# Two attention stages with MoE layers between: the layer normalisation's last step moves from DVE to ACT

### What does this kernel compute?

```python
def _layernorm(x, axis=-1, eps=1e-05):
    m = jnp.mean(x, axis=axis, keepdims=True)
    v = jnp.var(x, axis=axis, keepdims=True)
    return (x - m) / jnp.sqrt(v + eps)
...
    x = L0_attn_a_x
    x = x + _L0_attn_a_ref(_layernorm(x, axis=-1), ...)   # 8 heads, 2 KV heads, latent of 32
    x = x + _L0_ffn_ref(_layernorm(x, axis=-1), ...)      # 8 experts, top 2 by a router
    x = x + _L0_attn_b_ref(_layernorm(x, axis=-1), ...)   # 2 heads of 64, rotary
    x = x + _L0_ffn_ref(_layernorm(x, axis=-1), ...)
```

### Which lines change?

ACT applies the normalisation, and DVE computes one more value per row.

DVE computed (x - mean) * rstd for each tile. Now DVE computes shift = -mean * rstd once after the statistics, and ACT computes Identity(rstd * x + shift) tile by tile, at the same places of ORDER. The copies of dest into the last column of rows stay on DVE. DVE waits for ACT's normalisations before it overwrites the statistics.

```diff
@@ norm_stats
                 do(ins)
+            dve.scalar_tensor_tensor(out=s["shift"][:, cols], in0=mean, scalar=-1.0, in1=s["rstd"][:, cols], op0=ALU.mult,
+                                     op1=ALU.mult).then_inc(s["known"], 1)
@@ act_body
+                    def normalise(slot, out, tiles, done):
+                        for t in range(TPB):
+                            col = slot * TPB + t
+                            ins = act.activation(out(t), flat(x[:, bass.ds(tiles + t, 1), :]), ACT.Identity,
+                                                 bias=ln["shift"][:, col:col + 1], scale=ln["rstd"][:, col:col + 1])
+                        ins.then_inc(done, 1)
+
                     for s in order(part):
                         what, h = s
-                        if what == "prep" and h == 0:
+                        if what == "norm":
+                            m = n + h
+                            act.wait_ge(ln["known"], b + 2 + h)
+                            if h == 1:
+                                act.wait_ge(m_full, full + at[("prep", 0)][0] + 1)
+                            normalise(0, lambda t: xn[:, t, :], m * TPB, xn_ready)
+                        elif what == "r_norm":
+                            act.wait_ge(ln["known"], b + 3)
+                            act.wait_ge(rows_free, r + 1)
+                            normalise(1, lambda t: rows[:, 0, t, 0:D], r * TPB, r_normed)
+                        elif what == "prep" and h == 0:
@@ dve_body
-                    def normalise(slot, out, tiles, done):
-                        for t in range(TPB):
-                            col = slot * TPB + t
-                            ins = dve.tensor_scalar(out(t), flat(x[:, bass.ds(tiles + t, 1), :]), ln["mean"][:, col:col + 1],
-                                                    ln["rstd"][:, col:col + 1], ALU.subtract, ALU.mult)
-                        ins.then_inc(done, 1)
-
@@ dve_body, stats
+                            wait(dve, xn_ready, min(n + h, BATCH))
+                            wait(dve, r_normed, r if h else 0)
                             norm_stats(dve, ln, groups, chain(dve, ln_step, LN_LINKS * (b + 1 + h)))
-                        elif what == "norm":
-                            m = n + h
-                            if h == 1:
-                                dve.wait_ge(m_full, full + at[("prep", 0)][0] + 1)
-                            normalise(0, lambda t: xn[:, t, :], m * TPB, xn_ready)
@@ dve_body, r_norm
                                 dve.tensor_copy(rows[:, k, :, D].bitcast(I32), dest[:, k, bass.ds(r * TPB, TPB)])
-                            normalise(1, lambda t: rows[:, 0, t, 0:D], r * TPB, r_normed)
```

More of the change, by code:

```diff
@@ L208, in norm_scratch @@
             return dict(st=T("ln_st", [P, W, 6]), t=T("ln_t", [P, 4, W]), i=T("ln_i", [P, 2, W], I32),
-                        mean=T("ln_mean", [P, W]), rstd=T("ln_rstd", [P, W]))
+                        mean=T("ln_mean", [P, W]), rstd=T("ln_rstd", [P, W]), shift=T("ln_shift", [P, W]))
         def attention(kind):
@@ L937, in attention @@
                 set_up = N("set_up")
+                ln["known"] = N("ln_known")
                 n_i, n_t, n_c, one = T("n_i", [1, 2, E], I32), T("n_t", [1, 2, E]), T("n_c", [1, 2, E]), T("one", [1, E])
```

### What does the profiler show before the change?

One profiled execution on the slowest core, in us unless ns is written; L12 is line 12 of the kernel. 1 busy time (PEld: TensorE's weight loads), 2 busy tenths in 40 slices (PEclk: granted clock), 3 DMA queues, 4 the chain that ended last, 5 costly groups with the idle time before them and its releaser, 6 DMA issues. The chain is left out here.

```text
span 1385.4 us, 21217 instructions
## 1 busy us (share of the span) xinstructions
PE 1047.1 (76%) x5850; PEld 753.9 (54%) x5850; DVE 799.4 (58%) x2543; ACT 447.6 (32%) x1009; POOL 422.5 (30%) x530
## 2 busy tenths in 40 slices
PE   1777887887878626999993577788887319999990
PEld 1444554454545215999993344444555218999980
DVE  2654564654735353666664656666656536666655
ACT  0042332333333303555551122222112105555540
POOL 1032424424334321333331123244433222333330
PEclk9698787777877757999997697777666659999995
DMA  4233133131230011111112222222122011111116
GB/s 119 65 81 75 33 73 79 36 81 50 54 83 25 15 33 30 47 45 46 45 48 66 61 61 71 67 72 59 38 61 61 17 39 40 46 46 47 47 33 182
DMA packets 84653, 78.80 MB, mean 57 GB/s; under 512 B 17747, under 2 KB 62306, under 8 KB 84544
## 3 DMA queue, kind: packets, MB, share of 16 engines
q1 hardware_dynamic: 71680, 58.49, 17.6%
q0 software_dynamic: 8640, 16.87, 3.7%
q10 hardware_dynamic: 4224, 2.10, 0.5%
HBM read 28.57 MB, written 21.05 MB: 36 GB/s over the span
## 5 line engine op out<-in xcount | busy, mean ns | idle before, releaser
L1143 POOL DMA_INDIRECT by_token<-sb_y_out,sb_to_row x142 | 139.5, 982 | 311.8 <-DVE sb_y_out L1135 303.1
L1120 DVE TENSOR_TENSOR sb_h_lo<-ps_eh,sb_h_hi 128x512 fp32r<-128x512 f32 x142 | 98.3, 692 | 50.8 <-ACT sb_h_hi L1103 50.6
L544 PE MATMUL ps_ya<-sb_prob_a,sb_v_a 128*32 128x256 f32 (+3 forms) x512 | 99.3, 541 | 18.3 <-POOL sb_prob_a L821 18.3
L1126 DVE SCALAR_TENSOR_TENSOR sb_h<-ps_eg,sb_up 128x512 f32<-128x512 f32 x142 | 98.2, 692 | 24.6 <-PE ps_eg L1082 6.8
L544 PE MATMUL ps_ya<-sb_prob_a,sb_ones_c_a 128*32 128x256 f32 (+3 forms) x512 | 99.3, 541 | 0.0
L821 POOL TENSOR_SCALAR_AFFINE_SELECT sb_prob_a<-sb_prob_a 128x256 f32<-128x256 f32 x128 | 49.0, 407 | 162.1 <-ACT sb_prob_a L611 162.0
L863 POOL DMA_INDIRECT gathered<-sb_rows_b,sb_at_row_b x64 | 64.0, 999 | 109.6 <-DVEq L804 92.5
L1070 PE MATMUL ps_eh<-sb_ident,sb_h 128*128 128x128 f32 x568 | 93.4, 287 | 2.6 <-DVE sb_h L1126 2.6
L1089 PEld LDWEIGHTS ps_ey<-sb_w_down,sb_h_hi 128*128 128x128 f32 x568 | 87.2, 189 | 14.5 <-issue 3.3
L1089 PE MATMUL ps_ey<-sb_w_down,sb_h_hi 128*128 x568 | 91.7, 284 | 2.7 <-DVE sb_y_out L1135 2.7
L1103 ACT CAST sb_h_hi<-ps_eh 128x512 fp32r<-128x512 f32 x142 | 83.3, 587 | 23.4 <-PE ps_eh L1070 6.4
(11 more groups left out here) (312 smaller groups left out, 2587.7 us busy)
## 6 DMA issues: line engine op xcount, KB each, us to landing
sb_xg<-gathered SPq DMA_DIRECT2D x142, 64.5 KB, 1.9
sb_q_stack_a<-sb_q_hi_a SPq DMA_DIRECT2D x64, 128.0 KB, 2.4
sb_w_raw_a<-in_w_ffn SPq DMA_DIRECT2D x24, 256.0 KB, 2.7
sb_q_stack_a<-sb_q_lo_a SPq DMA_DIRECT2D x32, 128.0 KB, 2.4
sb_parts_b<-by_token SPq DMA_DIRECT2D x16, 256.0 KB, 3.4
sb_q_stack_b<-sb_q_hi_b SPq DMA_DIRECT2D x32, 128.0 KB, 2.3
sb_q_stack_b<-sb_q_lo_b SPq DMA_DIRECT2D x32, 128.0 KB, 2.4
sb_parts_out<-by_token SPq DMA_DIRECT2D x16, 256.0 KB, 4.8
```

The lines of the kernel that those rows point to most:

```text
L544: mm = pe.matmul(ps_y[y0:y0 + (DV if A else YM), kt * P:SEQ], left, w_h, start=(kt == 0), stop=(kt == TPB - 1), skip_group_check=True)
L1120: dve.tensor_tensor(h_lo[:, k, :], ps_h[:], h_hi[:, k, :].bitcast(F32), ALU.subtract).then_inc(hl_done, 1)
L1126: dve.scalar_tensor_tensor(out=h[:, k, :], in0=ps_g[k][:], scalar=0.0, in1=up[:, k, :], op0=ALU.max, op1=ALU.mult).then_inc(h_done, 1)
L1143: pool.indirect_dma_start(by_token, bass.IndirectOffsetOnAxis(ap=to_row[:, k:k + 1], axis=0), y[:, k, :], None, bounds_check=2 * TOKENS - ...
```

### How long did it take before?

| what | value |
|---|---|
| median of three runs | 1387.7 us |
| the profiled execution | 1387.42 us, span 1385.4 us |
| PE busy | 1047.1 us (76%) |
| DVE busy | 799.4 us (58%) |
| ACT busy | 447.6 us (32%) |
| POOL busy | 422.5 us (30%) |
| DVE normalisations, xn and rows of A, 32 each | 8.9 and 9.3 us, mean 343 and 356 ns |
| DVE normalisations, xn and rows of B, 32 each | 11.0 and 8.9 us, mean 407 and 343 ns |
| ACT cast of a 128x128 tile (expert steps) | mean 272 ns |

### Faster or slower?

Run time went up by 1.8%.

The changed kernel takes 1413.16 us (three runs, 1411.7 to 1414.5) against 1387.7 us: ratio 1.0185, 95% interval 1.0149 to 1.0221. It is 25 us slower, and 12 us above the top of the forecast range. The profiled execution spans 1409.7 us.

What follows compares the result with a forecast made beforehand. Both attentions were taken as bound by chains between PE and the engines emptying its PSUM. A 0, B 5 x 1.2 = 6 us, small losses elsewhere, about 1 us of gains: +5.5 us, so 1393 us, range 1384 to 1401.

Steps and rivals of the forecast that it cites:

- the path: Attention B: statistics, rows, PE's transposes, ACT's copy to xT, router matmuls, DVE's routing; five blocks lose 1.2 us each.
- the sign: Whole kernel: slower, sum +5.5 us; chance 0.40 of slower by over 0.5%.
- the length of ACT's tile: ACT's normalising tiles: up to 0.27 us each, from a 272 ns cast; four for rows 0.8 to 1.1 us.
- the delay of the copy: Attention B: xT copy about 1.2 us later behind rows, pv copies and xn; DVE starts routing that much later.
- The forecast of 0: Attention A: no change, as DVE's freed time only lengthens its wait for PE and ACT has room.
- The way to the other side: Attention A: freed DVE time reaches PE's maxima waits, 1 us in seven blocks, B's delay hidden; about 1380 us.

Runs made afterwards that it cites:

- the four forms: Changed kernel with ACT's tiles as Identity with scale alone, bias alone, neither, or plain copy, rest of the normalisation left out: 1394.27 us in one run.

### Why was the prediction wrong?

**The main cause.** In attention B, ACT copies the transposed rows out of PSUM to xT, and only then can PE multiply them with the router's weights and DVE route. The change puts eight tiles of 480 ns ahead of that copy in each block that normalises both xn and rows. Four such tiles take 1.65 us, against 1.11 us for DVE's four. The copy to xT starts 4.8 us after the end of the statistics instead of 2.1, and DVE's routing chain 7.3 instead of 3.8 us: 3.5 us in each of five blocks is 17 us of attention B's 21. The rest of these blocks took as long as before (181.5 against 181.8 us over the five stretches from a chain to the next statistics). That the place in ACT's queue is a cause is shown by moving xn behind the copy to xT on ACT, with no work changed: the kernel took 1401.9 us instead of 1413.2, and over the five blocks the chain came 10.6 us less late. That the length of the tiles matters too is shown by making them plain copies (294 ns, everything else in place): the kernel took 1391.0 us, though only 9.4 of these 22 us are found in the chain.

The offsets from the end of the statistics, worked out from starts in the timelines over the five blocks with both normalisations (the copy's differ by less than 0.05 us between them, of the chain the mean, least and most are given). The last column but one is PE's work from the first matmul of the output projection to the first of pv 0, the same instructions in every kernel, added up over five blocks; its length follows the granted clock:

| kernel | copy to xT | routing chain | PE stretch | time, us |
|---|---|---|---|---|
| before | 2.1 | 3.8 (3.8 to 3.8) | 43.1 | 1387.7 |
| changed | 4.8 | 7.3 (7.3 to 7.3) | 43.0 | 1413.2 |
| xn behind the copy to xT | 3.1 | 5.2 (4.8 to 5.7) | 40.4 | 1401.9 |
| xn and pv 1's copies behind it | 2.7 | 4.7 (4.4 to 5.0) | 40.2 | 1400.0 |
| rows of B on DVE | 3.6 | 6.0 (5.7 to 6.1) | 37.9 | 1397.7 |
| tiles as plain copies | 3.3 | 5.4 (5.0 to 5.8) | 40.7 | 1391.0 |

**Right: the path.** The prediction named the queue on ACT in attention B (rows, pv 1's copies, xn, then the copy to xT), five blocks that pay in full, and DVE waiting for the router's product. All of it is in the trace, in that order. It also put the sign right, with a chance of 0.40 for a clear slowdown.

**The step that failed: the length of ACT's tile.** The prediction took four tiles for 0.8 to 1.1 us, from the 272 ns of a cast without scale or bias per row, and so had the copy to xT late by 1.2 us and attention B by some 6 us. The tile with both operands takes 480 ns and four take 1.65 us; the copy came 4.8 - 2.1 = 2.7 us late. With the short tiles it came 3.3 - 2.1 = 1.2 us late, so this part of the sum was sound but for the length of the tile. The row that was needed, an ACT tile with two operands per row, is not in the trace before; nearest was a form without them, and it should have been a lower bound and not the estimate. The Trainium skill, "ScalarE: Activation LUTs", section "What ACT_TABLE_LOAD costs", gives 186 ns + 0.833 ns per column with immediate operands and about 93 ns more for each operand per row; an estimate by it for 128 columns is 293 ns bare and 479 ns with both. The traces agree: 294 and 480 ns. With the copy as late as measured, five blocks give 5 x 2.7 = 13 us for it alone, where the prediction had 6.

**A term that was missing: the clock of the router's matmuls.** The prediction let the delay of the copy pass to DVE unchanged. But the router's eight matmuls, which stand between them, took 1.87 us in each of the five blocks, at a granted clock of 0.50 (1.2 GHz), and 1.06 us before, at 0.91 to 1.00. That is 0.8 us of the 3.5 per block, 4 us in all. Ahead of them, in a middle block, PE had stood idle for 1.36 us, done 0.64 us of transposes and stood idle for 2.75 us; before it was 0.77, 0.63 and 0.68 us. The wait alone does not set their time: with xn moved behind the copy they took 1.06 to 1.88 us after waits of 1.08 us, and in the last block of every kernel 1.87 or 1.88 us after one of 0.68, again at 0.50. Over attention B they were busy 13.5 us instead of 9.3 (mean 339 and 272 ns). The groups by line show it, after and then before:

```profile
L569 PE MATMUL ps_mb<-sb_router,sb_xT_b 128*128 128x8 f32 x64 | 13.5, 339 | 17.0 <-ACT sb_xT_b L653 17.0
```

```profile
L567 PE MATMUL ps_mb<-sb_router,sb_xT_b 128*128 128x8 f32 x64 | 9.3, 272 | 6.2 <-ACT sb_xT_b L633 6.2
```

**Attention A: right in the steady blocks, short at the start.** The forecast of 0 holds for the middle blocks: DVE's gain only lengthens its wait for PE (its waits for the first scores of each group are 51.8 us in attention A after the change and were 39.5), and ACT's tiles fit into idle time with 0.49 us left, not 1.4. But the kernel with ACT normalising in A alone took 1390.2 us, 0.36% over before (0.16 to 0.56%). In the trace after, 0.8 us arise at the very first tiles (PE begins at 32.68 instead of 31.91 us), and the next three statistics come 0.5, 1.5 and 3.5 us later (the third at 138.2 instead of 134.7 us). PE's granted clock was lower on the way: 0.71 instead of 0.89 from 70 to 88 us, and 0.59 instead of 0.73 from 112 to 130 us. It recurs: in the traces of all five kernels in which ACT has the full tiles in attention A, PE begins 0.5 to 0.8 us later than before and the last statistics come 3.2 to 5.7 us later; with the shorter tiles of the plain copies and of the four forms PE begins 0.2 us earlier and they come 2.2 and 3.1 us later. They are set against a single trace from before, and which step makes the delay was not tried.

**The way to the other side that the prediction named** (DVE's freed time reaching PE's waits for the row maxima in A) did not happen: those waits were 3.9 us in attention A before and 4.0 after.

**What stays open.** The times do not follow the routing chain's offset alone. With rows of B on DVE and with plain copies the chain begins 2.1 and 1.6 us later than before in each of the five blocks, yet from the first to the last routing chain of attention B these kernels took 259.9 and 260.8 us against 259.6. The PE stretch in the table gave back 5.2 and 2.3 us of that against before. Whether the clock was higher because of the change in the queue, or by chance in these executions, isn't settled, and some 10 of the 22 us that the plain copies gave back have no cause shown.

### What carries over to other kernels?

Before a step moves to an engine that looks idle, list what that engine has to deliver behind it: an in-order engine that is 68% idle on average still delays its next copy by most of the new work's length (here 2.7 us for 3.3 us of tiles), and if a chain across engines hangs on that copy, the delay is paid in every block. Price the work by the form of the instruction, operands included: on ACT 294 ns without and 480 ns with a scale and a bias per row, against 343 ns on DVE with both. If the step must move, put it behind the copy that others wait for; here this alone gave back 11 of 25 us.

### What did the runs show of the hardware?

Each operand per row, scale or bias, adds 93 ns to an ACT tile of 128 columns (294, 386, 480 ns).

PE's work in a block of attention B from the output projection to pv 0 took 7.1 us at best and 9.5 us at most with the same instructions, in every kernel. Most of the difference lies in its uninterrupted part, which ran in 5.7 or in about 7.4 us by the granted clock. One such part each from the kernel before (stretch, length, busy times of PE, PEld, DVE, ACT and POOL, granted clock, DMA share, GB/s); PE was busy throughout both:

```profile
872.90:880.30 7.40, 7.40 (x24) 3.87 (x23) 1.93 (x3) 2.10 (x4) 2.66 (x4) 0.77 0.00 0
...
952.50:958.20 5.70, 5.70 (x23) 3.02 (x22) 1.95 (x3) 2.03 (x4) 3.32 (x4) 1.00 0.00 0
```

A clock of 1.00 is 2.4 GHz throughout, and 0.77 is a mix with the lower level of 1.2 GHz. Over five blocks the whole work took 43.1 us before, 43.0 after, 40.7 with plain copies and 37.9 with rows of B on DVE. That is 2 to 5 us less at a higher clock, which hides part of a longer chain in the last two. The kernel with all of attention B as before had both kinds of stretch as well, so a single trace can't tell a gain of this size from where the clock happened to change.

The clock also made a short group dear: eight router matmuls of 8 columns took 1.06 us at a granted clock of 1.00 and 1.87 us at 0.50.
